# Attention's opening: where the sixteen value tiles stand in the order of work, and which engine evacuates them

## What was changed

Values 0 to 7 are evacuated by DVE, values 8 to 15 by ACT, each with a semaphore of its own. In the opening each pair of values now stands behind a projection's split and head copies, not ahead of them. Values 8 and 9 stand ahead of the scores; values 10 to 13 stand behind scores 5, 13, 21 and 29 of the 32 (before, values 8 to 15 stood one behind each of the first eight scores). Value 14 stands between the combining of the maxima and their turning, value 15 behind the turning.

```diff
         def opening():
-            value = iter(range(TILES))
-            out = [("proj", 0, 0), ("proj", 0, 1)]
+            out, value = [("proj", 0, 0), ("proj", 0, 1)], iter(range(TILES))
             for p in range(PROJ):
-                out += [("value", 0, next(value)), ("value", 0, next(value)), ("split", 0, p)]
+                out.append(("split", 0, p))
                 out += [("top", 0, (p, h)) for h in range(HPG)]
+                out += [("value", 0, next(value)) for _ in range(V_DVE // PROJ)]
                 if p + 2 < PROJ:
                     out.append(("proj", 0, p + 2))
-            for piece in scores_of(1, 0) + scores_of(1, 1):
+            out += [("value", 0, next(value)) for _ in range(2)]
+            for i, piece in enumerate(scores_of(1, 0) + scores_of(1, 1)):
                 out.append(("score", 0, piece))
-                out += [("value", 0, v) for v in (next(value, None),) if v is not None]
-            return out + [("combine", 0, 0), ("maxima", 0, 1)]
+                if i % 8 == 5:
+                    out.append(("value", 0, next(value)))
+            out += [("combine", 0, 0), ("value", 0, next(value)), ("maxima", 0, 1)]
+            return out + [("value", 0, v) for v in value]
+
+        def values_done(eng, m):
+            if m < V_DVE:
+                eng.wait_ge(v_dve, m + 1)
+            else:
+                eng.wait_ge(v_act, m - V_DVE + 1)
...
                 def value(m):
                     if m >= 2:
-                        pe.wait_ge(v_ok, m - 1)
+                        values_done(pe, m - 2)
...
                         if n == 0 and i == 0:
-                            pe.wait_ge(v_ok, TILES)
+                            values_done(pe, V_DVE - 1)
+                            values_done(pe, TILES - 1)
...
-                    elif kind == "value":
+                    elif kind == "value" and what >= V_DVE:
                         act.wait_ge(v_ps, what + 1)
-                        act.activation(vo[:, what, :], acc[what % 2][:, :], ACT.Copy).then_inc(v_ok, 1)
+                        act.activation(vo[:, what, :], acc[what % 2][:, :], ACT.Copy).then_inc(v_act, 1)
...
+                    elif kind == "value" and what < V_DVE:
+                        dve.wait_ge(v_ps, what + 1)
+                        dve.tensor_copy(vo[:, what, :], acc[what % 2][:, :]).then_inc(v_dve, 1)
```

More of the change, by code:

```diff
@@ L432, in phase_b @@
         v_ps = sem("v_ps")
-        v_ok = sem("v_ok")
+        v_act = sem("v_act")
+        v_dve = sem("v_dve")
         smax = sem("smax")
@@ L454, in phase_b @@
         RECS = 8
+        V_DVE = 8
         PROJ = 2 * NQ
```

## The program it belongs to

```python
qkv = layernorm(h) @ W_qkv.T + b_qkv
q, k, v = split(qkv.reshape(B, S, 16, 96), 3)
q, k = rope(q), rope(k)
attn = softmax(where(causal, -10000, q @ k.T / sqrt(32)), axis=keys)
h = h + (attn @ v) @ W_out.T + b_out
h = h + routed_ffn(layernorm(h))        # 7 experts, 3 of them for each token, and a shared one
```

## Where the time went without the edit

| | before |
|---|---|
| time, median of 3 runs (lowest, highest) | 1239.83 us (1237.4, 1241.5) |
| time of the profiled execution | 1241.2 us |
| span of the profiled execution | 1239.3 us |
| PE busy, share of the span | 94% |
| DVE, ACT, POOL busy | 48%, 44%, 31% |
| PE busy of the stretch 200 to 300 us (attention) | 97.68 of 100 us |
| PE busy of the stretch 100 to 106 us | 2.78 of 6 us |

### One profiled run, no edit

The page is one execution under the profiler, slowest core; times in us unless marked ns, Lnnn a source line. Parts: engine busy times, 40 slices in busy tenths (PEclk is TensorE's granted clock), DMA queues, the critical chain, the costliest instruction groups (busy, mean ns, idle before and its releaser), DMA issues.

```text
span 1239.3 us, 19711 instructions
## 1 busy us (share of the span) xinstructions
PE 1161.7 (94%) x6136; PEld 826.8 (67%) x6136; DVE 594.2 (48%) x1302; ACT 539.8 (44%) x985; POOL 380.0 (31%) x378
## 2 busy tenths in 40 slices
PE   4687999999999997997999999999999999999995
PEld 3464444445444443886788888888888888888884
DVE  3337777777777873445573546222242224222221
ACT  3464676776776765233212345222332224222221
POOL 7231343333333322111047313222332223222221
PEclk9877999999999999997999999999999999999998
DMA  4021121211211210522125468432362323323332
GB/s 160 21 70 30 40 52 36 52 43 29 67 37 35 52 52 2 195 103 82 47 47 175 145 201 278 129 68 53 58 166 52 68 53 53 68 52 67 54 56 30
DMA packets 52103, 95.37 MB, mean 77 GB/s; under 512 B 10950, under 2 KB 11206, under 8 KB 51860
## 3 DMA queue, kind: packets, MB, share of 16 engines
q1 hardware_dynamic: 35540, 60.78, 15.8%
q0 software_dynamic: 14144, 28.99, 13.0%
q10 hardware_dynamic: 2304, 4.20, 1.4%
HBM read 49.62 MB, written 27.37 MB: 62 GB/s over the span
## 4 chain that ended last, share of the span: by engine, by line
PE 50%; DVE 1%; DMA 0%; ACT 0%; issue 0%; POOL 0%; ACTq 0%; POOLq 0%; DVEq 0%
PE e_ps_g L46 16%; PE e_ps_u L46 15%; PE e_ps_y L46 15%; PE e_ps_h L1550 2%; PE e_ps_x L1513 2%; DMA out<-shared,e_pairs 0%; POOL out L1474 0%; DVE e_hs L1655 0%; ACT L1209 0%; DVE r_eqt L1236 0%; DVE r_gt L1234 0%; DVE r_gts L1238 0%; DVE r_eq L1235 0%; DVE r_rank L1239 0%; DVE e_xl L1627 0%
## 5 line engine op out<-in xcount | busy, mean ns | idle before, releaser
L1474 POOL DMA_INDIRECT out<-shared,e_pairs x54 | 86.7, 1605 | 336.7 <-ACT shared L1571 308.7
L46 PE MATMUL e_ps_g<-W,e_xh 128*128 (+1 forms) x560 | 181.6, 405 | 2.3 <-DVE e_xl L1627 2.3
L46 PE MATMUL e_ps_y<-W,e_hh 128*128 (+1 forms) x560 | 178.2, 399 | 1.8 <-DVE e_hl L1663 1.8
L46 PE MATMUL e_ps_u<-W,e_xh 128*128 (+1 forms) x560 | 172.6, 389 | 0.0
L725 PEld LDWEIGHTS b_sc_t<-W 97*128 97x128 f32 x384 | 67.9, 188 | 137.8 <-ACT b_e L797 83.2
L1655 DVE TENSOR_TENSOR e_hs<-e_ps_u,e_sg 128x512 f32<-128x512 f32 x70 | 48.4, 691 | 231.8 <-PE e_ps_u L46 231.7
L725 PE MATMUL b_sc_t<-W 97*128 97x512 f32 (+3 forms) x384 | 144.6, 406 | 8.7 <-ACT b_e L797 5.2
L797 ACT ACTIVATE b_e<-b_sc_t 128x512 f32<-128x512 f32 (+3 forms) x256 | 119.5, 486 | 69.4 <-PE b_sc_t L725 66.8
L838 DVE CUSTOM_DVE_ANT_0 b_ring<-b_ring,mask_q 128x128 f32<-128x128 f32 (+3 forms) x256 | 118.8, 518 | 30.7 <-PE b_ring L705 30.1
L46 PEld LDWEIGHTS e_ps_u<-W,e_xh 128*128 128x128 f32 x560 | 105.3, 188 | 22.2 <-issue 0.3
L705 PE MATMUL b_ring<-W 96*128 96x512 f32 (+3 forms) x384 | 115.5, 360 | 3.5 <-issue 2.1
(11 more groups left out here) (204 smaller groups left out, 1849.9 us busy)
## 6 DMA issues: line engine op xcount, KB each, us to landing
shared<-in_w SPq DMA_DIRECT2D x14, 1024.0 KB, 8.0
W<-W SPq DMA_DIRECT2D x128, 64.0 KB, 2.0
W<-b_lo SPq DMA_DIRECT2D x128, 64.0 KB, 2.0
shared<-in_wg SPq DMA_DIRECT2D x7, 1024.0 KB, 8.4
out<-c_h SPq DMA_DIRECT2D x16, 256.0 KB, 2.1
xn<-c_xn SPq DMA_DIRECT2D x16, 256.0 KB, 2.1
shared<-out ACTq DMA_DIRECT2D x16, 256.0 KB, 3.2
out<-shared SPq DMA_DIRECT2D x16, 256.0 KB, 3.7
```

Of the source, the lines that this page charges most:

```text
L46: last = pe.matmul(out, l, r, start=(i == 0), stop=(i == len(terms) - 1))
L1474: pool.indirect_dma_start(out=t["out"], out_offset=bass.IndirectOffsetOnAxis(ap=pairs[:, a.at, 0:1], axis=0), in_=y[:, a.u, :], in_offset= ...
```

## A guess before measuring

The prediction took the kernel as bound by PE overall, but the opening as PE waiting for SP's stacking, its own values and DVE's maxima. It summed 1.7 + 5.0 - 0.5 = 6.2 us, so 1233.6 us, range 1229.5 to 1237.5.

## On the chip

New time over old: 0.9961, so close to no change.

| | before | after |
|---|---|---|
| time, median of 8 runs (lowest, highest) | 1240.23 us (1237.4, 1243.01) | 1235.07 us (1234.63, 1237.86) |
| ratio to before, 95% interval | | 0.9961 (0.9948 to 0.9973) |
| span of the profiled execution | 1239.3 us | 1233.0 us |
| time of the profiled execution | 1241.2 us | 1234.97 us |

The kernel is faster by 0.39%, 5.2 us by the medians. The changed kernel's lines are numbered anew: POOL's addition is L648, ACT's split L790, the stacking L610, DVE's copy of a value L842, ACT's L798, a score L719, its reduction L853, the combining L863, a transposed score L739, the weighing of values by the exponentials L758.

The account below looks back on a forecast made before the run.

Parts of the forecast that it names:

- The scores at DVE's pace: First sixteen scores: DVE sets the pace from the first one, eight taking 4.9 us in place of about 10, saving 5.0.
- the 0.5: Among the scores: values kept there may cost 0.5 us of the 5.0 saved, as the ring lets PE run ahead.
- The earlier start: Start of the scores: split 2.3 us sooner with value evacuations on DVE, second lot at about 70.5; 1.7 us counted.
- SP's transfers decide when the first score starts: Opening: SP's transfers follow closely, 2.5 us for four, from the split to the first score at 81.43 us.
- Values 14 and 15 cost nothing around the combining: Around the combining and the row's transfer: these values fall where PE is idle, so they cost nothing.
- DVE's eight copies stand where it waits anyway: Opening: the eight value copies moved to DVE fall where DVE waits anyway; no cost was put in the sum.
- what the opening loses comes off the end nearly whole: Attention behind the opening is full of PE work, so the opening's saving, 6.2 us, should shorten the kernel nearly whole.
- The rival that was named: Scores and first unit: thinner PE work leaves TensorE at 0.50 clock, gain eaten, 1244 us; chance of slower 0.05.

## Review

### Why the prediction came out as it did

The main cause of the gain: the opening up to the first transposed score fell from 45.30 to 38.73 us, 6.6 us. Of this 5.0 us came from taking eight values (the value projections of eight token tiles) out from between the first scores, so that DVE's sixteen unmasked reductions followed one another in 9.58 us instead of 14.62, and 1.6 us from the reductions starting sooner.

Most of the gain needs no work moved to DVE. With only the later eight values moved and ScalarE evacuating all sixteen, the reductions took the same 9.58 us and the kernel 1236.5 us (ratio to before 0.9973, 0.9962 to 0.9985), which these runs cannot part from the 1235.07 us of the whole change (0.9948 to 0.9973). The rest of the change brought the first transposed score another 2.5 us forward, but only 0.1 us of that was left at the first weighing of values by the exponentials, in one profiled execution of each. With only the first eight values moved behind the splits and copied by DVE the kernel took 1238.3 us. DVE's copies are needed once all values stand in the new order: with ScalarE evacuating everything there it took 1240.2 us, as before. DVE's copies with the values at their old places were not tried.

- **That the time falls, by about 6 us, to 1233.6 us (range 1229.5 to 1237.5).** It fell by 5.2 us. The opening gained 6.6 us where 6.2 were summed. That the sum came this close is partly luck: it left out a loss of 2.2 us behind the opening and a part of the gain that lies behind attention (both below).
- **The scores at DVE's pace, 5.0 us, less 0.5 for values kept among them.** It was 5.04 us, and the values among the masked scores cost 0.14. The four-bank ring hid the rest, at full clock. With only the later eight values moved, a part of the masked scores ran at half clock (granted 0.57 from 92.5 to 100.5 us) and the same values cost 1.0 us, so the 0.5 was a fair middle. Not all of the 5.04 us is the place of the values. Before, TensorE ran at half its clock from the first score on for 5.7 us (granted 0.50), and the first three pairs of score and value took 1.7 to 1.8 us each. With the values left among the scores, but the first eight copied by DVE, the pairs ran at full clock, 0.93 us each, and the reductions took 13.71 us, 1.5 of them one wait for ScalarE. So by an estimate from these rows about 2.4 us of the 5.04 were the half clock, and the rest the values themselves.
- **The earlier start, 1.7 us by SP's transfers.** DVE's first reduction came 1.56 us sooner, but by other steps than those given. The split did start 2.25 us sooner, counted from the first projection, as forecast, but not because of DVE: with ScalarE evacuating every value in the new order it started just as early, since the values then stand behind it. What DVE's copies give is that the two value banks come free in time: the first score starts 18.55 us behind the first projection with them and 23.66 without. The first score could start 2.31 us sooner than before: that was measured with the later values left among the scores. In the change it starts 1.18 sooner, since values 8 and 9 stand ahead of it, and TensorE waited 2.27 us for DVE's copies before it got to values 6 to 9 (before, 2.42 us for ScalarE ahead of values 6 and 7). DVE then began 0.43 us behind the first score's start instead of 0.81, as TensorE had its full clock there. The size was nearly right; the step "SP's transfers decide when the first score starts" was not.
- **Values 14 and 15 cost nothing around the combining.** Right: from the combining to the first transposed score it took 2.83 us before and 2.72 after.
- **DVE's eight copies stand where it waits anyway.** Right for DVE: ahead of its second and third pair of rotations it still waited 1.29 and 1.44 us for POOL.
- **That what the opening loses comes off the end nearly whole.** This is the step that failed. From the first transposed score to the first weighing the kernel took 13.32 us instead of 11.13: 2.2 of 6.6 us were given back. In both kernels TensorE entered the unit at 1.2 GHz; after the change the half clock lasted 9.5 us of dense work, against 4.3 before. With TensorE kept busy in the idle stretch ahead, by repeating the last two values' matmuls, the clock stayed at 1.00 and the same stretch took 9.68 us. So the clock is shown to set the length of this stretch. That the change brings the longer half clock is not shown: with only the later eight values moved, the steps from the maxima on are the same, and there it lasted 4.1 us and the stretch took 10.97. Each kernel was profiled in one execution. Behind the first weighing the rest of attention passed everything on: it took 375.4 to 375.6 us from there to the first matmul behind attention in all six kernels that were run.
- **The rival that was named, half clock through the scores and into the first unit, at 1244 us.** Half of it happened. Through the scores the clock was 1.00, not 0.50, and nothing was held up there; the fall came only in the idle stretch around the maxima (between 100.0 and 100.5 us, 0.4 to 0.9 us ahead of the unit), where the turned maxima and their transfer are awaited. The price was 2.2 us, not all of the gain.

The Trainium skill, "TensorE: Matmul & The Clock Gate", section "HAM oscillation — how this bites in real kernels", describes matmul groups parted by waits for transfers: in the wait the engine is throttled, and the next group starts at half rate. The trace of the change agrees: behind 6.86 us with 3.84 us of work the next 6 us were granted 0.50; with the idle stretch filled, 6.42 us of work in 6.91, they were granted 1.00. Not every kernel fell in the wait itself: before, the clock was down to 0.50 some 9 us ahead of the unit, among the masked scores, and with only the later eight values moved it was still 0.99 in the first 0.2 us of the unit and 0.50 behind that.

One more thing stays open. Up to the first matmul behind attention the profiled execution had gained 4.2 us, yet its span is 6.3 us shorter; it started its first projection 0.4 us later, so 2.6 us more were gained behind attention. From there to DVE's first product in the experts it took 101.85 us before and 99.22 after. Over the six kernels' profiles it was 99.1 to 99.2 in two and 101.1 to 101.8 in four, and the code of that stage is the same in all six. In the short matmuls that close the stage the same group differs like this, before:

```profile
575.83 1.84 PE L46 MATMUL c_ps_g<-c_gw,shared 128*128 128x7 f32 x8 [0.73 <-issue]
```

and after:

```profile
572.00 1.03 PE L46 MATMUL c_ps_g<-c_gw,shared 128*128 128x7 f32 x8 [0.73 <-issue]
```

That is the clock again: TensorE was granted 0.50 in the first of these groups and 1.00 in the second. Whether the changed opening favours the faster of the two or the profiled executions merely fell so was not tried. The kernel before has such a step from execution to execution without any change: of 29 further executions four took 1236.6 to 1237.2 us, with a mean granted clock of 0.974, and the others 1238.5 to 1242.1 us, with 0.968 to 0.973. Its profiled execution took 1241.2 us, 1.0 above its median, and that of the changed kernel lies at its median. So of the 6.3 us between the two profiles 1.1 are this choice of executions, and about 1.0 of the measured 5.2 us is not accounted for by the opening and the first unit of these profiles.

### What to carry to other kernels

Where a slower engine consumes what TensorE produces through a ring of banks, side work on TensorE is nearly free as long as the ring covers it: one piece for every eight results here (0.14 us in all at full clock), not one for each. Side work put ahead of such a stage needs an evacuating engine that is not queued behind something late; with ScalarE in DVE's place the same order was worth nothing (1240.2 us). A change of two parts is worth taking apart: here the simpler part, without DVE, took 1236.5 us, which these runs cannot tell from the whole. And a stage that is shortened in front of dense matmuls should be followed up to where those matmuls run at their full clock again: in the profiled execution a third of the opening's gain was gone by then.

### What the runs showed of the hardware that was not expected

Once dense work began, the half clock lasted very differently long, and not by the idle time just ahead of it. From the first transposed score on, with TensorE busy throughout, the first matmul at full pace came 4.3 us later in the kernel before, 9.5 us later after the change, 9.5 with the first eight values alone moved and copied by DVE (103.54 to 113.04 us) and 4.1 with the later eight alone moved (103.03 to 107.12 us). The idle time that ended at the first transposed score was 2.22, 1.52, 2.21 and 1.67 us in these four. From there to the first weighing it took 11.1, 13.3, 13.3 and 11.0 us. Nor does it go by how long the clock had been down: it fell to 0.50 between 97.5 and 98.0 us in the kernel before, 9 us ahead of the unit, and between 92.5 and 93.0 us with the first eight alone, 10.5 to 11 us ahead; after the change it fell between 100.0 and 100.5 us, just ahead of the unit, and with the later eight alone between 103.0 and 103.5 us, just behind its start. These are four executions, one of each kernel. What picks one or the other was not tried.
